# Embedding, norm and projection of the next batch inside the attention of each batch

### What is the reference?

```python
h = x.reshape(8, 1024, 29) @ W_tok + pe            # image tokens
h = concatenate([h, txt], axis=1)                  # (8, 1536, 128)
z = layernorm(layernorm(h)) * gamma + beta         # eps 1e-5 in both
q, k, v = z @ Wq.T + bq, z @ Wk.T + bk, z @ Wv.T + bv
pos = sinusoid(1536) @ Wpos.T
score = ((q + u) @ k.T + rel_shift((q + v_bias) @ pos.T)) / sqrt(128)
h = h + softmax(score) @ v @ Wo.T + bo
h = h + moe_ffn(layernorm(h))                      # 8 experts
```

### Which lines change?

Only batch 0 is embedded, normed and projected in the front stage. Batches 1 to 7 are handled inside the attention of the batch before, a third (512 tokens) in every two units, for six of the eight units of a batch. The first unit of such a pair loads, embeds (EX, EE) and norms (LA, LB, LD, LE), the second turns (EZ) and projects (EQ, EK, EW). The two norms become one row pass on ScalarE, with a root by a power on GpSimd and one refining step on VectorE. Buffers shrink to make room: three turns of probabilities instead of four, two slots instead of three or four for the position queries and the diagonals, one sums buffer for a batch's end instead of three. The loops hold pairs of units, written out for each pair of a batch; the last batch is written out apart, its last unit prepares no successor, and the spare rows behind the stored queries, keys and values are gone.

```diff
@@ embed_block, all_turns
-            turn(-1, 1, None, 2, False)
-            with eng.Fori(0, B // 2 - 1) as i:
-                for p in range(2):
-                    turn(2 * i + p, p, i, 2, True)
-            turn(B - 2, 0, B // 2 - 1, 1, True)
-            turn(B - 1, 1, B // 2 - 1, 0, True)
+            turn(-1, 1, None, 1, False)
+            turn(0, 0, 0, 0, True)
@@ plans
+PLAN_TEXT = {21: "LA0", 24: "LB0", 27: "LD0", 29: "LE0"}
+PLAN_IMAGE = {17: "EX0", 19: "EE0", **PLAN_TEXT}
+PLAN_PARTS = {13: "EZ0", 17: "EQ0", 19: "EK0", 21: "EW0"}
+UNIT_PLANS = (PLAN_IMAGE, PLAN_PARTS, PLAN_IMAGE, PLAN_PARTS, PLAN_TEXT, PLAN_PARTS, {}, {})
-TURNS = 4
+TURNS = 3
@@ attend_block, buffers
-        ta, tb, af = sb("ta", [P, NC, CH]), sb("tb", [P, NC, CH]), sb("af", [P, NC, CH])
-        dt = sb("dt", [P, 4, 3 * DW])
+        ta, tb, af = sb("ta", [P, 2, CH]), sb("tb", [P, 2, CH]), sb("af", [P, 2, CH])
+        dt = sb("dt", [P, 2, 3 * DW])
-        sums, cx = sb("sums", [P, S]), sb("cx", [P, S])
+        sums, cx = sb("sums", [P, CH]), sb("cx", [P, S])
@@ turns
-            with eng.Fori(0, B) as b:
-                with eng.Fori(0, NH // HEADS) as hp:
-                    for n in range(HEADS):
-                        ...
-                batch_end(b)
+            with eng.Fori(0, B - 1) as b:
+                for part in range(NH // 2):
+                    with eng.Fori(0, 1) as once:
+                        at = eng.snap(b + once)
+                        for n in range(2 * part, 2 * part + 2):
+                            unit(at, n, AHEAD, True, 2)
+                batch_end(b, b * SHARED_B + FIRST.size + SHARED_B - NC)
+            plans = [BARE] * (NH - 1) + [LAST]
+            for n in range(NH):
+                unit(B - 1, n, plans, False, NH - 1 - n)
+            batch_end(B - 1, (B - 1) * SHARED_B + FIRST.size + sum(plan.size for plan in plans))
@@ sync, stores (one third)
+                def store_parts(b, k, c):
+                    ...
+                    sp.wait_ge(s_halves, c + 1)
+                    for part in range(2):
+                        sp.dma_start(io.QP[units, part, :, cols], halves[:, 0, part, :]).then_inc(s_parts, 16)
+                        sp.dma_start(io.KP[units, :, part, cols], halves[:, 1, part, :]).then_inc(s_parts, 16)
+                    ...
+                    sp.dma_start(rows, vals[:, :, :, :].rearrange("p h t w -> p h (t w)")).then_inc(s_parts, 16)
@@ tensor, new steps
+                    elif kind == "EX":
+                        ...
+                        for t in range(TC):
+                            ins = pe.transpose(shared[0][0:F_IN, t * P:(t + 1) * P], x8[:, t, :], g.ident[:, :])
+                    elif kind == "EE":
+                        ...
+                        for t in range(TC):
+                            ins = pe.matmul(shared[1][:, t * P:(t + 1) * P], xt[:, t * P:(t + 1) * P], g.wtok[:, :],
+                                            start=True, stop=True)
+                    elif kind == "EZ":
+                        pe.wait_ge(s_z, c + 2)
+                        ...
+                        for t in range(TC):
+                            ins = pe.transpose(shared[0][:, t * P:(t + 1) * P], z[:, t, :], g.ident[:, :])
+                    elif kind in ("EQ", "EK"):
+                        ...
+                        pe.matmul(shared[which][:, :], g.wt[:, which, :], xnc, start=True,
+                                  stop=True).then_inc(s_shared, 1)
+                    elif kind == "EW":
+                        ...
+                        for t in range(TC):
+                            ins = pe.matmul(shared[0][:, t * P:(t + 1) * P], xnc[:, t * P:(t + 1) * P], g.wt[:, 2, :],
+                                            start=True, stop=True)
@@ scalar, row pass and batch's end
+                    if kind == "LE":
+                        act.wait_ge(s_root, 5 * c + 5)
+                        act.wait_ge(s_vals, c + 1)
+                        for t in range(TC):
+                            ins = act.activation(z[:, t, :], hc[:, t, :], ACT.Identity, bias=shift[:, t:t + 1],
+                                                 scale=root[:, t:t + 1])
...
-                        act.activation(sums[:, cols], shared[1][:, :], ACT.Identity).then_inc(s_copied, 1)
+                        if k:
+                            act.wait_ge(s_cx, b * (2 * NC) + 2 * k)
+                        act.activation(sums[:, :], shared[1][:, :], ACT.Identity).then_inc(s_copied, 1)
@@ vector, norm
+                    if kind == "LA":
+                        ...
+                        for t in range(TC):
+                            ins = dve.bn_stats(st[:, t, :], hc[:, t, :])
+                    elif kind == "LB":
+                        ...
+                        for t in range(TC):
+                            ins = dve.bn_aggr(mv[:, t, :], st[:, t, :])
+                        ...
+                        dve.tensor_scalar(var[:, :], mv[:, :, 1], 1.0 + EPS, EPS * EPS, ALU.mult,
+                                          ALU.add).then_inc(s_var, 1)
+                    elif kind == "LD":
+                        dve.wait_ge(s_pow, c + 1)
+                        ...
@@ gpsimd
+                        if kind == "LB":
+                            pool.wait_ge(s_var, c + 1)
+                            pool.tensor_tensor(root[:, :], var[:, :], expo[:, :], ALU.pow).then_inc(s_pow, 1)
```

More of the change, by code:

```diff
@@ L281, in _ @@
                 all_turns(sp, turn)
-                for p in range(2):
-                    sp.wait_ge(s_out[p], 16 * 5 * (B // 2 + 1))
+                sp.wait_ge(s_out[0], 16 * 5 * 2)
             @block.gpsimd
@@ L470, in unit_order, with __init__ @@
         steps.append(("S", n))
-        for name in PLAN.get(n, "").split():
+        for name in (PLAN.get(n, "") + " " + extra.get(n, "")).split():
             steps.append((name, next(maxima)) if name == "PRE" else (name[:-1], int(name[-1])))
     return steps
+class UnitPlan:
+    def __init__(self, order):
+        banks = {"R": (0, 1), "X": (0, 1), "GUARD": (0,), "EX": (0,), "EE": (1,), "EZ": (0,), "EQ": (0,), "EK": (1,),
+                 "EW": (0,)}
+        self.order = order
+        uses = [(kind, n) for kind, n in order if kind in banks or kind == "M"]
+        taken = [set((n % 2,) if kind == "M" else banks[kind]) for kind, n in uses]
+        self.size = len(uses)
+        self.nth = {x: i for i, x in enumerate(uses)}
+        self.read = {x: max([j + 1 for j in range(i) if taken[i] & taken[j]], default=0) for i, x in enumerate(uses)}
 def reached(need):
@@ L487 @@
 PLACE = {m: i for i, m in enumerate(MAXIMA)}
[L488 to L493, removed]
+BARE = UnitPlan(unit_order({}))
+FIRST = UnitPlan([(kind, n) for kind, n in BARE.order if kind not in ("S", "PV", "EV")])
+LAST = UnitPlan([(kind, n) for kind, n in BARE.order if kind in ("S", "PV", "EV")])
+AHEAD = [UnitPlan(unit_order(extra)) for extra in UNIT_PLANS]
 NEEDS_A = reached(lambda m: min(NC - 1, (m // NC + 1) * P // CH))
 NEEDS_DG = reached(lambda m: m // NC // 3 if m % NC == m // NC // TC else -1)
-SHARED = len(USES)
-SHARED_B = SHARED * NH + NC
+SHARED_B = sum(plan.size for plan in AHEAD) + NC
 LINKS_PREP = 2 * 4
 LOADS = 8
-TURNS = 4
+TURNS = 3
+LINKS_LN = 3
+PARTS = 5
 def attend_block(nc, ctx, io, g):
@@ L532, in attend_block @@
         o_bank = bank("o_bank")
-        s_clear, s_ahead = sem("cleared"), sem("unit_ahead")
+        s_clear = sem("cleared")
+        s_ex, s_hc, s_hst, s_ln, s_z, s_xn, s_halves, s_vals, s_parts = (
+            sem(n) for n in ("tokens_in", "tokens_embedded", "tokens_stored", "norm_chain", "normed", "scaled",
+                             "halves", "values", "parts_stored"))
+        s_root, s_half, s_var, s_pow, s_expo = (
+            sem(n) for n in ("root", "half", "variance", "power", "exponent"))
+        s_begun = sem("store_begun")
         s_load = [sem("loaded0"), sem("loaded1")]
@@ L567, in scores, with values @@
             ins.then_inc(s_score, 1)
-        def values(pe, q, p, u, nth):
+        def values(pe, q, p, u):
             pe.wait_ge(s_exp, u * STEPS + TC * (q + 1) + 3)
@@ L576, in values, with turned @@
                 ins = pe.matmul(o_bank[VW * i:VW * (i + 1), :], vo[p][:, VW * t:VW * (t + 1)],
[L577 removed]
+                                pt[:, (q % TURNS) * TC + i, :], start=(q % 3 == 0), stop=(q % 3 == 2),
                                 tile_position=(0, VW * i))
             ins.then_inc(s_pv, 1)
[L581 to L583 removed]
+        def turned(pe, k, plan, use):
+            pe.wait_ge(s_sread, use + plan.read["R", k] + 1)
             cols = slice(k * CH, (k + 1) * CH)
@@ L587, in turned, with mapped, diagonal @@
                       stop=True).then_inc(s_shared, 1)
-        def mapped(pe, k, v, use):
+        def mapped(pe, k, v, plan, use):
             pe.wait_ge(s_af, v * NC + k + 1)
[L592 to L597, removed]
```

(163 more changed lines are left out.)

145 lines of the change are left out of this document (91 added, 54 removed).

### What does the profiler show before the change?

One profiled execution on the slowest core, in us unless ns is written; L12 is line 12 of the kernel. 1 busy time (PEld: TensorE's weight loads), 2 busy tenths in 40 slices (PEclk: granted clock), 3 DMA queues, 4 the chain that ended last, 5 costly groups with the idle time before them and its releaser, 6 DMA issues. The chain is left out here.

```text
span 4457.4 us, 95970 instructions
## 1 busy us (share of the span) xinstructions
PE 3935.2 (88%) x32578; PEld 2310.9 (52%) x32579; DVE 2802.5 (63%) x5042; ACT 1997.3 (45%) x3485; POOL 805.3 (18%) x832
## 2 busy tenths in 40 slices
PE   5749999999999999999999999999999999740598
PEld 3425554555455545554555455545554555540597
DVE  6746666666666666666666666666666666680244
ACT  2314554554454544554554454544544545210354
POOL 1211111111111111111111111111111111117444
PEclk8769999999999999999999999999999999865799
DMA  3530000000000000000000000000000001365321
GB/s 107 177 113 26 23 23 27 23 22 21 27 23 22 21 29 21 22 21 29 21 22 21 29 21 22 21 29 21 22 21 29 21 24 28 107 212 164 99 82 53
DMA packets 140177, 205.45 MB, mean 46 GB/s; under 512 B 34241, under 2 KB 100128, under 8 KB 138637
## 3 DMA queue, kind: packets, MB, share of 16 engines
q1 hardware_dynamic: 129884, 171.70, 13.1%
q0 software_dynamic: 9808, 27.37, 1.7%
HBM read 128.96 MB, written 85.95 MB: 48 GB/s over the span
## 5 line engine op out<-in xcount | busy, mean ns | idle before, releaser
L789 ACT ACTIVATE pt<-score 128x512 f32<-128x512 f32 x2304 | 1369.0, 597 | 1302.3 <-PE score L566 1284.6
L566 PE MATMUL score<-xh,kt 128*128 128x512 f16 (+9 forms) x7552 | 1834.7, 299 | 49.5 <-DMA xh<-nmh 30.1
L845 DVE TENSOR_REDUCE part_max<-pre 128x1 f32<-128x512 f32 x2340 | 1554.3, 688 | 439.0 <-PE pre L629 361.7
L566 PE MATMUL score<-xl,kt 128*128 128x512 f16 (+9 forms) x3776 | 1115.1, 298 | 0.0
L566 PEld LDWEIGHTS score<-xh,kt 128*128 128x128 f16 x7552 | 716.9, 98 | 472.2 <-DMA xh<-nmh 78.3
L629 PE MATMUL pre<-kt,xh 126*128 126x512 f16 (+10 forms) x4355 | 879.7, 284 | 22.7 <-ACT xh L768 14.2
L629 PEld LDWEIGHTS pre<-kt,xh 126*128 126x128 f16 (+1 forms) x4355 | 371.7, 106 | 422.2 <-DVE part_max L845 160.9
L576 PE MATMUL o_bank<-pt,vo 128*32 128x512 f32 x4608 | 534.2, 596 | 0.0
L879 POOL TENSOR_TENSOR af<-ta,tb 128x512 f32<-128x512 f32 x195 | 246.9, 1266 | 1468.5 <-DVE tb L824 1439.1
L882 POOL TENSOR_TENSOR dgl<-dt,dgh 128x387 f16<-128x387 f32 x260 | 240.3, 924 | 1376.6 <-ACT dgh L772 1376.6
L566 PEld LDWEIGHTS score<-xl,kt 128*128 128x128 f16 x3776 | 371.2, 99 | 194.6 <-issue 27.4
(11 more groups left out here) (196 smaller groups left out, 3912.6 us busy)
## 6 DMA issues: line engine op xcount, KB each, us to landing
kt<-k_parts SPq DMA_DIRECT2D x195, 96.0 KB, 2.9
routed_rows<-in_blank SPq DMA_DIRECT2D x64, 225.8 KB, 3.1
ex_rows<-routed_rows SPq DMA_DIRECT2D x56, 258.0 KB, 2.7
vo<-v_rows SPq DMA_DIRECT2D x65, 192.0 KB, 2.4
v_rows<-vals SPq DMA_DIRECT2D x8, 1536.0 KB
q<-q_parts SPq DMA_DIRECT2D x66, 96.0 KB, 2.0
xh<-q_parts SPq DMA_DIRECT2D x130, 48.0 KB, 2.9
xl<-q_parts SPq DMA_DIRECT2D x130, 48.0 KB, 2.3
```

What stands on the lines that cost most here:

```text
L566: ins = pe.matmul(out[:, x - lo:y - lo], w, r, start=(i == 0), stop=(i == len(passes) - 1))
L789: act.activation(pt[:, TC * ((GROUPS * nth + n // TC) % TURNS) + n % TC, :], score[n % 3][:, :], ACT.Exp).then_inc(s_exp, 1)
L845: dve.tensor_reduce(part_max[:, n:n + 1], pre[PLACE[n] % 2][:, :], AX.X, ALU.max).then_inc(s_max, 1)
```

### How fast was the old version?

| what | value |
|---|---|
| median of the timed runs | 4454.0 us |
| the profiled execution's own time | 4459.09 us |
| its span | 4457.4 us |
| TensorE busy | 3935.2 us (88%) |
| VectorE busy | 2802.5 us (63%) |
| ScalarE busy | 1997.3 us (45%) |
| GpSimd busy | 805.3 us (18%) |
| attention's first matmul | at 281.7 us |
| attention, 312 to 3807 us | 54.6 us for each of 64 units |

### What did the forecast say?

Prediction: TensorE bounds attention, the front is a chain of passes across engines; -185 + 92 + 20 + 18 + 25 - 18 = -48, so 4405 us, between 4360 and 4452; faster 0.83.

### What happened to the run time?

Faster: a run takes 2.6% less time than it did.

The kernel after takes 4338.81 us (median of four runs, 4335.7 to 4339.59) beside 4454.24 us before (4452.11 to 4458.6): ratio 0.9737, 95% interval 0.9723 to 0.975, or 115 us less. The profiled execution has a span of 4337.2 us, 120.2 us less than that of before.

A forecast was written before the change was run, and what follows sets the result against it.

The forecast's parts named there:

- The main cause: Front stage: handling one batch there instead of eight was to save 185 us.
- The price on TensorE: Attention stage: 21 projections at 3.4 us (71 us) and 14 embeddings at 1.5 us (21 us), together +92 us.
- The first step that failed: the loops: Attention loops of two units instead of four: about 12 more instruction-stream restarts at about 1.5 us, +18 us.
- The second step that failed: VectorE: Attention, 21 units: VectorE, already reducing every step from the 17th, gets up to 4.8 us more; 1.2 us each on TensorE, +25.
- One sums buffer: Batch ends: reciprocals in turn with ScalarE's copies, an estimated 2.5 us more for each of 8 batches, +20 us.
- The last unit without a successor: End of attention: the last unit prepares no successor, -18 us.
- Three turns of probabilities instead of four: Attention: fewer turns of probabilities should cost nothing, as the value products come in threes.
- The way to the other side: Attention: norm's chain delays exponentials and row maxima by 2.5 us in 42 units, +105, 4510 us; slower given 0.11.

### Why was the prediction right in its direction and wrong in its size?

The forecast was 4405 us, between 4360 and 4452; the kernel takes 4338.8. It went the way foreseen, but by 115 us instead of 49. Two waits that were added to the sum are not there: those of the loops and most of those of VectorE.

**The main cause, foreseen and right.** Embedding, norm and projection of seven batches left a front stage in which TensorE was busy 136 of 212 us, and went into a stage bound by TensorE. The forecast said 185 us saved; attention's first matmul came 183.9 us earlier. With the moved work alone put back the kernel took 4432.3 us instead of 4338.8: some 90 us of the 115 are this move (88 to 94, as the kernel before differed by 5.6 us between the two comparisons), 183 won in front less 92 paid in attention.

**The price on TensorE, right.** The forecast took 3.4 us for a projection and 1.5 us for an embedding, 92 us in all. The timeline of the kernel after shows what each takes out of TensorE's order, from its start to that of the next matmul. Here the transposes, the query projection and the values of one third, and then the transposes and the embedding of another:

```profile
1132.59 0.60 PE L827 MATMUL shared<-ident_sb,zc 128*128 128x128 f32 x4
1133.03 0.38 PE L588 MATMUL score<-xh,kt 128*128 128x512 f16 x1
...
1137.88 1.02 PE L833 MATMUL shared<-zc,wt 128*128 128x512 f32 x2
1138.74 0.27 PE L588 MATMUL score<-xh,kt 128*128 128x255 f16 x1
...
1143.85 1.05 PE L838 MATMUL shared<-wt,zc 128*128 128x128 f32 x8
1144.74 0.38 PE L588 MATMUL score<-xh,kt 128*128 128x512 f16 x1
...
1192.57 0.60 PE L815 MATMUL shared<-ident_sb,x8c 128*29 128x128 f32 x4
1193.00 0.27 PE L588 MATMUL score<-xh,kt 128*128 128x255 f16 x1
...
1195.35 1.15 PE L820 MATMUL shared<-wtok,xtc 29*128 29x128 f32 x8
1196.44 0.39 PE L588 MATMUL score<-xh,kt 128*128 128x511 f16 x1
```

0.44 + 0.86 + 0.91 (keys, not shown) + 0.89 = 3.1 us for a projection, 0.43 + 1.09 = 1.5 us for an embedding; 21 and 14 times, 86 us. The stage grew by 91.6 us when the work came in. Where an engine fills its stage, the price of added work is its pitch in that engine's order, and one can read it beforehand.

**The first step that failed: the loops.** The forecast said that loops of two units instead of four mean about 12 more restarts of the instruction stream, at 1.5 us each, +18 us; no row and no run shows that price. It counted loops, and what costs is the jump back. Each of the new inner loops runs once, so it has nothing to jump back for, and the kernel after shows no wait of that size between two of them (with the moved work put back, two of seven batches showed one of 2.1 and 2.0 us, for a store that came late, cause open); the jump in the middle of each batch went away with the old inner loop. With only that loop written out in the kernel before, it became 13 to 28 us faster (4438.9 us), and the unit there went from about 54.7 to 52.0 us. Against +18 that is a miss of about 40 us, the largest. Taking away only ScalarE's table load at the loop's head did not change the kernel's time (ratio 0.9998).

**The second step that failed: VectorE.** The forecast put 1.2 us a unit on TensorE, +25 us, because VectorE has a reduction per step from the 17th step on. The units with a norm alone grew by 0.1 to 0.2 us, and all that the stage paid beyond TensorE's own 86 us is 5 us. The work was also smaller than the "up to 4.8 us" of the forecast: 2.2 us for a norm and 1.4 for an embedding's copy and addition, 3.6 us at most in one unit. Yet the reasoning was not idle: with 2.4 us more of statistics in the same units the kernel took 63 us more, 2.9 us a unit, and in three portions 44 us more. In the unit that has the norm alone, its 2.2 us fit into what room there was, and of the next 2.4 us 2.2 showed. The step mis-sized the room by assuming that a quarter of the work shows, when the first part shows next to nothing and the next nearly all, or more than all where an embedding shares the unit.

**The small terms, right.** One sums buffer: +20 forecast; put alone into the kernel before, it cost 10 to 20 us. The last unit without a successor: -18 forecast, and the last unit, up to the copy of its last values, went from 54.6 to 36.7 us. Three turns of probabilities instead of four: units without new work take 52.0 us, 52.1 before, so no cost is seen.

**The way to the other side** was that the norm's chain over three engines would hold up the queues by 2.5 us in 42 units. It did not: the chain (variance, power on GpSimd 1.0 us, five small steps on VectorE, four row passes on ScalarE) cost 0.1 to 0.2 us where it stands alone in a unit.

The sum of the forecast was -48 us, the profiled executions differ by -120 (the medians by -115). Of the 72 us between, 25 are the moved work in attention (117 forecast with VectorE's share, 91.6 paid), 47 are loops, sums buffer and the other smaller buffers together (+38 forecast; -8.6 in batches 0 to 6 of the kernel with the moved work put back, against the kernel before), 2 are the last batch and the stages behind, and the front gives 2 back.

### What carries over to other kernels?

Work of a serial stage that moves into a stage bound by one engine is paid at its pitch on that engine: here 92 us bought 183. Count jumps back taken, not loops: a loop that runs once had no visible cost in the kernel after, a jump back in the middle of a full stage cost about 2.7 us each time. An engine that is busy for two thirds of a stage may have its room used up at one place of the plan: measure the room there by adding work before putting more in.

### What did the runs show of the hardware that was not expected?

At a jump back in the middle of a batch TensorE stood still for 1.7 to 2.2 us, ScalarE, where the profile shows it, for about 3 us ("issue"), and the jump cost the unit 1.7 to 3.3 us, differently from batch to batch of one run. Twelve statistics instructions of 128 columns in a row took 2.41 us, 0.20 us each, although each is recorded with 0.277 us: a row of these short instructions overlaps. Why the jump costs what it does, no run here tells apart further; without the table load it still cost about 2.1 us.
